# The first strip of a fused GroupNorm and FFT-filter convolution block, cut at column 30 in place of 48

## What was changed

Window 0 is 30 columns wide in place of 48, and window 1 is 98 in place of 80. Window 0 reads columns up to 31 (of a strip's 32 in one part) and so waits for part 0 alone (`t_there`). Its operations on VectorE are dealt out from half of part 0 on, in place of 1.4 parts, and ScalarE's centre taps come one part earlier, with an empty part behind them. Where the output matmuls cut a window into blocks of at most 512 elements, window 0 now has one block of 15 rows (two before), and window 1 has four, of 4, 5, 5 and 1 rows (three before).

```diff
-FIRST_COLS = 3 * PC // 2
+FIRST_COLS = PC - 2
 WINDOWS = ([(0, 1, SR - 1, 0, FIRST_COLS), (0, 1, SR - 1, FIRST_COLS, SIDE - FIRST_COLS)]
...
         def t_there(w):
 
-            return USE["t", 0, 1, KT - 1] + 1 if w == 0 else t_whole(win_strip(w))
+            return USE["t", 0, 0, KT - 1] + 1 if w == 0 else t_whole(win_strip(w))
...
                 if w == 0:
 
                     between = (
+                        ([], [], c2[:1], c2[1:], []),
+                        ([], c1[:1], c1[1:], [], []),
                         MOST * ([],),
-                        ([], [], c2[:1], c2[1:], []),
-                        (c1[:1], c1[1:], [], [], []),
                         ([], [], g2nd[:1], g2nd[1:], []),
                     )
...
-                        done = (part - 1.4) / (PARTS - 1.4) if w == 0 else part / PARTS
+                        done = (part - 0.5) / (PARTS - 0.5) if w == 0 else part / PARTS
```

## What the kernel has to compute

```python
def _L0_conv_ref(x, fft_filter, w_in, w_dw, w_out):      # x: 2 x 384 x 256 x 256, P = 8
    t = jnp.einsum('bchw,oc->bohw', x, w_in)
    tp = t.reshape(b, hid, hb, P, wb, P)
    tf = jnp.fft.rfft2(tp, axes=(3, 5))
    tf = tf * fft_filter[None, :, None, :, None, :]
    tp = jnp.fft.irfft2(tf, s=(P, P), axes=(3, 5))
    t = tp.reshape(b, hid, h, w)
    t = conv_general_dilated(t, w_dw, (1, 1), padding='SAME', feature_group_count=hid)   # 3 x 3, depthwise
    x1, x2 = (t[:, :hid // 2], t[:, hid // 2:])
    g = jax.nn.gelu(x1, approximate=False) * x2
    return jnp.einsum('bchw,oc->bohw', g, w_out)
...
x = x + _L0_conv_ref(_gn(x), ...)                        # _gn: GroupNorm of 32 groups
```

## Baseline

| what | value |
| --- | --- |
| median of 3 runs | 921.38 us |
| the profiled execution | 922.29 us, span 920.5 us on core 0 |
| VectorE (DVE) busy | 803.6 us, 87% |
| TensorE (PE) busy | 611.5 us, 66% |
| ScalarE (ACT) busy | 408.3 us, 44% |
| the chain that ended last | DVE 32%, DMA 28%, PE 24%, issue 12% |

### One profiled run, no edit

The page is one execution under the profiler, slowest core; times in us unless marked ns, Lnnn a source line. Parts: engine busy times, 40 slices in busy tenths (PEclk is TensorE's granted clock), DMA queues, the critical chain, the costliest instruction groups (busy, mean ns, idle before and its releaser), DMA issues.

```text
span 920.5 us, 9965 instructions; the slowest of 8 cores (915.9 to 920.5 us)
## 1 busy us (share of the span) xinstructions
PE 611.5 (66%) x3629; PEld 559.5 (61%) x3629; DVE 803.6 (87%) x939; ACT 408.3 (44%) x698; POOL 76.5 (8%) x83
## 2 busy tenths in 40 slices
PE   0155500000010079899998999999999999999996
PEld 0144400000010079798997999999999999998655
DVE  4688889878968846999999899999999999999895
ACT  0033300000010003446776777778688688775432
POOL 0000000000000000011032020120120120210001
PEclk9996655555555579999999999999999999999999
DMA  8999998999999900037499598798897897787818
GB/s 271 322 324 334 333 312 288 336 340 341 339 340 342 311 23 1 1 69 117 100 184 177 128 240 189 206 233 193 207 231 200 205 227 192 192 172 215 220 46 222
DMA packets 60484, 200.76 MB, mean 218 GB/s; under 512 B 27716, under 2 KB 29844, under 8 KB 41492
## 3 DMA queue, kind: packets, MB, share of 16 engines
q1 hardware_dynamic: 42340, 151.56, 49.9%
q0 software_dynamic: 18096, 48.57, 29.4%
HBM read 149.58 MB, written 25.36 MB: 190 GB/s over the span
## 4 chain that ended last, share of the span: by engine, by line
DVE 32%; DMA 28%; PE 24%; issue 12%; ACT 2%; SPq 2%; POOL 0%; DVEq 0%; ACTq 0%
DMA t_buf<-in_x_all 25%; DVE acc L1277 17%; DVE y L1169 7%; PE ps L748 5%; PE ps L802 4%; DMA acc<-tmp 3%; DVE tf L1240 3%; PE ps L711 3%; PE ps L712 3%; PE ps L713 3%; PE ps L680 2%; DVE acc L1292 2%; DVE g L1326 1%; SPq L545 1%; PE ps L779 1%
## 5 line engine op out<-in xcount | busy, mean ns | idle before, releaser
L1277 DVE SCALAR_TENSOR_TENSOR acc<-t_buf,taps,acc 128x2048 f32<-128x2048 f32 (+4 forms) x216 | 387.4, 1799 | 5.6 <-ACT acc L952 1.9
L1169 DVE BATCH_NORM_STATS2 y<-t_buf 128x6 f32<-128x512 f32 x366 | 224.4, 680 | 63.5 <-DMA t_buf<-in_x_all 58.5
L680 PE MATMUL ps<-dft_s,xt 128*128 128x128 f32 x822 | 129.3, 300 | 156.4 <-DMA xt<-in_x_px 156.4
L680 PEld LDWEIGHTS ps<-dft_s,xt 128*128 128x128 f32 x822 | 125.3, 215 | 162.9 <-DMA xt<-in_x_px 157.9
L845 ACT ACTIVATE bx_hi<-ps 128x384 fp32r<-128x384 f32 x115 | 56.7, 493 | 161.3 <-PE ps L680 157.9
L711 PE MATMUL ps<-wi_hi,bx_hi 128*128 128x384 f32 x345 | 126.8, 368 | 1.5 <-DVE tf L1240 1.3
L712 PE MATMUL ps<-wi_lo,bx_hi 128*128 128x384 f32 x345 | 117.0, 339 | 0.0
L713 PE MATMUL ps<-wi_hi,bx_lo 128*128 128x384 f32 x345 | 116.9, 339 | 0.0
L748 PE MATMUL ps<-dftt_s,tf 128*128 128x128 f32 (+1 forms) x816 | 107.2, 277 | 12.7 <-DVE tf L1240 12.7
L748 PEld LDWEIGHTS ps<-dftt_s,tf 128*128 128x128 f32 x816 | 103.5, 192 | 16.6 <-DVE tf L1240 16.5
L873 ACT ACTIVATE t_buf<-ps,beta 128x512 f32<-128x512 f32 (+1 forms) x102 | 69.7, 685 | 75.4 <-PE ps L748 75.1
(11 more groups left out here) (100 smaller groups left out, 775.3 us busy)
## 6 DMA issues: line engine op xcount, KB each, us to landing
t_buf<-in_x_all SPq DMA_DIRECT2D x88, 1024.0 KB, 16.1
xt<-in_x_px SPq DMA_DIRECT2D x68, 384.0 KB, 6.8
y<-in_x_own POOLq DMA_DIRECT2D x18, 1024.0 KB, 12.4
out<-y SPq DMA_DIRECT2D x18, 1024.0 KB, 6.5
tmp<-tmp POOLq DMA_DIRECT2D x12, 1024.0 KB, 8.1
acc<-tmp POOLq DMA_DIRECT2D x12, 1024.0 KB, 9.4
t_buf<-in_x_all SPq DMA_DIRECT2D x8, 256.0 KB, 13.8
y<-in_x_own POOLq DMA_DIRECT2D x3, 600.0 KB, 14.1
```

The costliest lines, as they stand in the source:

```text
L680: mm = nc.tensor.matmul(dft_bank(n)[:, k * P:(k + 1) * P], xt[:, u % XRING, q, k * P:(k + 1) * P], dft_s[:], start=(k == 0), stop=(k == KT ...
L1169: ins = nc.vector.bn_stats(bnst[:, at:at + 6], ring[:, n % RING, i * BN:(i + 1) * BN])
L1277: nc.vector.scalar_tensor_tensor(dst, src, weight, dst, ALU.mult, ALU.add).then_inc(tap[k], 1)
```

## On the chip

Run time went up by 1.3%.

The changed kernel takes 935.06 us (931.38 to 937.14, 4 runs) against 921.6 us (920.0 to 923.43, 4 runs): a ratio of 1.0132, 95% interval 1.0092 to 1.0173. The forecast was 919.8 us. The profiled execution took 937.14 us; its slowest core is now core 6, with 935.4 us, and the cores lie between 923.2 and 935.4, where they lay between 915.9 and 920.5.

What follows compares the result with a forecast made beforehand. VectorE, then TensorE, was taken to bound the first step, and VectorE the second. The terms -7.5 + 5.9 + 0.8 - 1 gave about -1.8 us, hence 919.8 us, range 917.3 to 922.6.

Steps and rivals of the forecast that it cites:

- VectorE's total work is unchanged, and a tap costs 1.04 ns an element: VectorE, whole kernel: same total work, so only idle time counts; taps take 0.97 us at 720 elements, 1.47 at 1200.
- The first step ends 7.5 us earlier, because the taps need one part in place of two: First strip step: taps may begin near 349 instead of 355.32, and the step ends near 379 instead of 386.23.
- the 36.7 us allowed for TensorE's matmuls: First step: 16 pairs of nine matmuls of 0.18 us and four inverses of 2.69 take TensorE 36.7 us from about 342.
- The second step takes 5.9 us more for 270 more elements, less about 1 us of waiting: Second step: 24 wider VectorE operations add 6.7 us, less 0.8; perhaps 1 us of the 1.38 us GELU wait is saved.
- The third step loses 0.8 us, and perhaps a little for 15 more output matmuls: Third step: about 0.8 us more; output matmuls rise from 45 to 60, which may cost a little.
- The sum ends there: the transfers of the pieces, and every step behind the third, stand at nothing: Whole kernel: terms covered the first three steps only, with none for the pieces' transfers or later steps.
- The way to the other side: First step gains under 6 us through a GELU wait, second pays fully, third's matmuls delay TensorE: 923.5 us; slower had chance 0.17.

## Looking back

### Why the prediction was wrong

The forecast was 919.8 us (917.3 to 922.6), 1.8 us faster than 921.6 (from the 921.38 us known ahead of it, the same sum gives 919.6); measured were 935.06 us. The main cause is the width of 30 columns itself: changed alone, it makes the time 932.3 us (ratio 1.0125), in two halves of about the same size. One half is where the cut falls in memory: with the cut at 32 columns (byte 128 of a 512-byte row) in place of 30 (byte 120) the same kernel takes 926.8 us (ratio 1.0052), 5.5 less, and with the old layout moved by only two columns, from byte 192 to 184, it takes 926.5, 4.8 more than the kernel before beside it (921.8). The other half is VectorE work moved from a step in which it had 12.4 us of idle time to one in which it had 1.7.

The steps below are those of the strips, told by VectorE's filter multiplications, one per pair of patches: times are counted from pair 4, as the median of the eight cores, and the first step ends with pair 20, the second with 36, the third with 52 and the fourth with 68.

- *VectorE's total work is unchanged, and a tap costs 1.04 ns an element.* Right: busy 803.6 and 804.4 us; taps of 0.69 us at 450 elements and 1.75 at 1470.
- *The first step ends 7.5 us earlier, because the taps need one part in place of two.* The gain measured 3.8 us. With the new width and the old start of the taps it is 5.3 us (39.5 against 44.8), so the earlier start brought no gain. The new dealing put the first product, which waits for GELU, one filter multiplication earlier, ahead of the part whose evacuation (ScalarE's write to t_buf) stands before GELU in ScalarE's order: VectorE waited 5.61 us there in place of 1.43, and TensorE behind it ran at a granted clock of 0.52 from 375.7 to 378.9 us. With that product two taps later the step ends at 38.8. That is 6.0 us less and still not 7.5: the 36.7 us allowed for TensorE's matmuls were a little short, as TensorE is busy 37.4 of the 38.8 us (core 0).
- *The second step takes 5.9 us more for 270 more elements, less about 1 us of waiting.* It took 9.0 us more. The work was sized rightly (VectorE was busy 52.0 us in the step before and 57.8 after), the wait had the wrong sign: the GELU wait grew from 1.38 to 4.38 us, and TensorE, idle for 4.02 us meanwhile, went on at a granted clock of 0.52. The step has three output blocks of the first piece in it in place of six, which shifted the shares by which operations are dealt out, so that three taps in place of two came ahead of the last multiplication of the third part. With one of them behind it again, pairs 28 to 32 took 18.6 us in place of 21.6, and the whole kernel 932.7.
- *The third step loses 0.8 us, and perhaps a little for 15 more output matmuls.* It lost 2.3 us. The matmuls are not the main reason: with three output blocks of the second piece in place of four, pairs 36 to 64 took 118.7 us against 119.5 (before: 114.4), and the kernel 935.3.
- *The sum ends there: the transfers of the pieces, and every step behind the third, stand at nothing.* This is the step that failed outright. I looked at the pieces as work of VectorE and TensorE and gave their transfers no term. Over the cores, the store of the narrow piece took 4.5 to 4.8 us before and 6.7 to 10.7 after, that of the wide piece 6.4 to 7.4 and 8.2 to 12.1. The last of them stands just ahead of the transfer that adds taps into acc, whose first packet began 2.5 to 2.9 us after its issue before and 2.8 to 6.0 after. ScalarE's wait for it in the fourth step grew from 2.7 to 3.5 us to 4.7 to 8.7, and the fourth step from 66.5 to 69.7.
- *The way to the other side* named the GELU wait and a full payment in the second step, at 923.5 us. Its direction was right and its waits were there, but it held less than a fifth of the 13 us.

The parts, by the median core at pair 132, where the changed kernel is 10.9 us late: 3.8 us for the moved work with its waits (32 columns against 48), 5.2 for 30 columns against 32 (4.6 of them behind pair 36, where the slow stores act) and 1.9 for the earlier start and dealing. The 3.8 us are -5.1 in the first step, +7.9 in the second, +1.3 in the third and -0.3 behind it. The time lost 13 us and not 11 because it is that of the slowest core: at pair 132 the cores lay within 1 us of each other before (490.3 to 491.2) and within 11 after (497.4 to 508.3), as the longer wait varies from core to core: the two cores with the longest wait in the fourth step (8.7 and 8.0 us) are the two latest at pair 132, that with the shortest (4.7) is the first. Why one core's transfers collide more than another's is open.

What makes a piece slow at byte 120 or 184 is open. In SBUF the rows lie at the same columns of a 512-byte row of the tile y as in the output, so these runs do not tell the side that is read from the side that is written. And 128 and 192 are multiples of 64, 120 and 184 of 8 only, so they do not tell which multiple is needed. The Trainium skill, "DMA: Bandwidth & Descriptors", section Specifications, says that transfers under 512 B are done by read-modify-write. All pieces of all these kernels are under it, those that took 4.5 us too, so the trace shows that the size alone doesn't decide; the position of the cut does.

### What to carry to other kernels

When a tile's boundary moves, look at the byte at which the rows of its stores start and end, before counting elements: 225 KB cut at byte 120 took longer to store than 360 KB cut at byte 192, and the cost was paid a step and a half later by whatever shared the DMA engines. Moving work into an idle step helps only if it comes from a step that is bound by the same engine; here it went the other way, out of the step with idle time. And where operations are dealt out by a share, a change of the shares moves single operations past hand-overs between engines: list what stands ahead of each hand-over, as one tap of 1.75 us in the wrong place cost 3 us.

### What the runs showed of the hardware

- Stores whose rows are cut at byte 192 or 128 of 512 took 4.4 to 4.8 us for the narrow piece and 6.4 to 7.7 for the wide one, on all cores; cut at byte 184 or 120, over the six kernels that have such a cut, they took 6.3 to 10.7 and 7.9 to 12.7. A shift by 8 bytes (192 to 184) was enough, with bytes and pieces nearly the same.
- A slow store holds up a transfer that another queue issues 2 us behind it: the 1,024 KB accumulation into acc was done 9.7 us after its issue behind the store before, and 14.2 behind the slow one. On core 6, of the 3.8 us by which its last packet ended later, 2.8 were a later first packet.
- After 4.0 us of idle time the same eight matmuls took 2.08 us in place of 1.16, with a granted clock of 0.52 from 423.5 to 426.7 us, which is nearly all at the lower of the two levels (1.2 and 2.4 GHz); after 2.3 us of idle time they took 1.16. On core 2 an equal idle time of 4.00 us was followed by 1.70 us.
